# Attention and feed-forward kernel: waiting for VectorE's second copy only where its bank is written, that copy ahead of a reciprocal, and the third batch's rows moved within the last slots

**Profile.** The page is one execution under the profiler, slowest core; times in us unless marked ns, Lnnn a source line. Parts: engine busy times, 40 slices in busy tenths (PEclk is TensorE's granted clock), DMA queues, the critical chain, the costliest instruction groups (busy, mean ns, idle before and its releaser), DMA issues.

```text
span 262.5 us, 6451 instructions
## 1 busy us (share of the span) xinstructions
PE 250.0 (95%) x2474; PEld 184.4 (70%) x2474; DVE 188.0 (72%) x471; ACT 195.9 (75%) x483; POOL 176.7 (67%) x215
## 2 busy tenths in 40 slices
PE   7878999999999999999999999999999999998973
PEld 3456777777777767777777777777777786775863
DVE  1687778787787777667788767668877667677234
ACT  3788888888886868886887767896888657976320
POOL 1847888989767548787678448666588456864742
PEclk9999999999999999999999999999999999999987
DMA  6950000000000000000000000000000000000000
GB/s 173 262 168 0 2 2 0 2 2 1 2 0 2 1 4 0 2 0 2 2 0 22 0 4 1 2 0 2 2 0 24 0 2 1 2 0 4 18 5 20
DMA packets 5582, 4.87 MB, mean 19 GB/s; under 512 B 496, under 2 KB 4592, under 8 KB 5552
## 3 DMA queue, kind: packets, MB, share of 16 engines
q1 hardware_dynamic: 5440, 4.26, 6.2%
q10 hardware_dynamic: 112, 0.20, 0.4%
HBM read 3.93 MB, written 0.52 MB: 17 GB/s over the span
## 4 chain that ended last, share of the span: by engine, by line
PE 83%; DVE 9%; ACT 3%; DMA 2%; issue 1%; POOL 1%; POOLq 0%; DVEq 0%
PE pv_bank L760 19%; PE score_bank L730 16%; PE ptr_lo L747 11%; PE ptr_hi L766 5%; PE proj_bank L684 4%; PE ptr_lo L684 3%; DVE negmax L542 3%; PE proj_bank L686 3%; PE proj_bank L685 3%; PE pv_bank L684 2%; PE pv_bank L686 2%; PE pv_bank L685 2%; PE ptr_hi L781 2%; DMA x_sb<-in_x 2%; PE ptr_hi L789 2%
## 5 line engine op out<-in xcount | busy, mean ns | idle before, releaser
L256 POOL TENSOR_TENSOR probs<-probs,rden 128x512 f32<-128x512 f32 x125 | 127.7, 1040 | 62.4 <-DVE rden L547 58.5
L399 ACT ACTIVATE probs<-score_bank,negmax 128x512 f32<-128x512 f32 x128 | 87.9, 687 | 15.8 <-DVE negmax L542 14.1
L542 DVE TENSOR_REDUCE negmax<-score_bank 128x1 f32<-128x512 f32 x128 | 84.4, 681 | 1.0 <-PE score_bank L730 0.3
L557 DVE COPY probsT<-ptr_hi 128x512 f32<-128x512 f32 x63 | 42.9, 682 | 27.8 <-PE ptr_hi L747 27.3
L760 PE MATMUL pv_bank<-probsT,values 128*64 128x256 f32 x496 | 60.4, 385 | 0.0
L747 PEld LDWEIGHTS ptr_lo<-ident,probs 64*128 64x128 f32 x504 | 38.1, 138 | 18.0 <-issue 13.0
L747 PE MATMUL ptr_lo<-ident,probs 64*128 64x64 f32 x504 | 42.8, 225 | 2.2 <-DVE probs L552 1.0
L760 PEld LDWEIGHTS pv_bank<-probsT,values 128*64 128x64 f32 x496 | 32.8, 136 | 15.7
L747 PE MATMUL ptr_hi<-ident,probs 64*128 64x64 f32 x504 | 42.9, 225 | 0.0
L405 ACT ACTIVATE probsT<-ptr_lo 128x512 f32<-128x512 f32 x63 | 37.4, 593 | 3.3 <-PE ptr_lo L747 2.4
L747 PEld LDWEIGHTS ptr_hi<-ident,probs 64*128 64x128 f32 x504 | 38.1, 138 | 0.0
(11 more groups left out here) (157 smaller groups left out, 382.2 us busy)
## 6 DMA issues: line engine op xcount, KB each, us to landing
ctx_sb<-in_ctxT SPq DMA_DIRECT2D x1, 576.0 KB, 8.5
wq_sb<-in_Wq SPq DMA_DIRECT2D x2, 256.0 KB, 5.4
wo_sb<-in_Wo SPq DMA_DIRECT2D x1, 512.0 KB, 9.5
w_sb<-in_w SPq DMA_DIRECT2D x2, 256.0 KB, 7.5
wk_sb<-in_Wk SPq DMA_DIRECT2D x2, 192.0 KB, 5.4
wv_sb<-in_Wv SPq DMA_DIRECT2D x2, 192.0 KB, 5.6
x_sb<-in_x SPq DMA_DIRECT2D x1, 384.0 KB, 6.9
out<-out_sb SPq DMA_DIRECT2D x3, 128.0 KB, 2.3
```

Of the source, the lines that this page charges most:

```text
L256: nc.gpsimd.tensor_tensor(probs[:, u % 2, i, :], probs[:, u % 2, i, :], rden[:, u % 2, i:i + 1].to_broadcast([P, NK]), ALU.mult).then_inc( ...
L399: nc.scalar.activation(probs[:, u % 2, i, :], score_bank[i][:, :], ACT.Exp, bias=negmax[:, u % 2, i:i + 1], accum_out=den[:, u % 2, i:i + ...
L542: nc.vector.tensor_reduce(negmax[:, u % 2, i:i + 1], score_bank[i][:, :], AX_X, ALU.max, negate=True).then_inc(maxed, 1)
L557: nc.vector.tensor_copy(probsT[:, u % 2, :, :, cols(2 * qt + 1, DH)], src[:, :].rearrange("k (h t q) -> k h t q", h=2, t=KT)).then_inc(hi_ ...
```

**Starting point.**

| what | before |
|---|---|
| time, median of 3 runs | 263.31 us (263.28 to 264.36) |
| the profiled execution, its time | 264.34 us |
| the profiled execution, its span | 262.5 us |
| granted TensorE clock, mean | 0.99 of full speed |
| PE busy | 250.0 us (95%) |
| DVE / ACT / POOL busy | 188.0 / 195.9 / 176.7 us (72% / 75% / 67%) |
| chain that ended last | PE 83%, DVE 9%, ACT 3%, DMA 2%, issue 1%, POOL 1% |
| L557, VectorE's copies of `ptr_hi` | 63, 682 ns each |
| L547, VectorE's reciprocals | 128, 158 ns each |
| L256, GpSimd's normalising | 125, 1040 ns each |

**Computes.**

```python
x = x + xattn(layernorm(x), ctx)      # x (4, 256, 128), ctx (4, 512, 96)
#   q = x @ Wq; k = ctx @ Wk; v = ctx @ Wv          16 heads of 64
#   attn = softmax(q k^T / 8);  out = (attn v) @ Wo + bo
x = x + ffn(layernorm(x))
#   h = relu(t @ w1 + b1); y = t + h @ w2 + b2      128 -> 512 -> 128
#   layernorm(y) * gamma + beta
```

**Patch.** TensorE's wait for the second `ptr_hi` copy after the query projection is kept only in slots in which an instruction that follows writes `ptr_hi` or belongs to the batch's row work there; in slot 3 of a batch it is put directly ahead of the transposes that write that bank. In slots 2, 3, 4, 6, 7, 11, 15, 19, 23, 24, 27 and 30 the key projection (or in slot 30 what comes next) no longer stands behind it; the next slot's own wait for that copy stays. On VectorE the reciprocal of row tile 1 moves from ahead of that copy to behind it, in every slot. The function `finish_y` is split in two: for the third batch, the addition that empties the bank of the second layer moves from the end of slot 29 into slot 30, behind its first two row maxima, and the statistics of these rows move to the end of slot 30.

```diff
@@ -573,13 +573,15 @@
                     dve.wait_ge(tb2_made, fb * TT)
                 apply_norm(t_sb, x2, mv2, rs2, t, t_made)
 
-            def finish_y(fb):
+            def keep_y(fb):
                 dve.wait_ge(tb2_made, fb * TT + TT)
                 dve.wait_ge(y_done, fb + 1)
                 if fb > 0:
                     dve.wait_ge(y_centred, fb)
                 nc.vector.tensor_tensor(y_sb[:, :, :], y_bank(fb)[:, 0:NQ].rearrange("p (t d) -> p t d", t=TT),
                                         tb2[:, :, :], ALU.add).then_inc(y_made, 1)
+
+            def stats_of_y(fb):
                 dve.wait_ge(y_made, fb + 1)
                 for t in range(TT):
                     stats(st3, mv3, y_sb, t, ln3_stats, ln3_aggr, fb * TT + t)
@@ -615,6 +617,9 @@
                     row_max(u + 1, 1)
                 if u == 0:
                     keep_transposed(0, 1)
+
+                if u + 2 == UNITS:
+                    keep_y(LAST - 1)
                 if fb >= 0 and p == TT_SLOT:
                     norm2(fb, 0)
                     norm2(fb, 1)
@@ -626,10 +631,10 @@
                     keep_k_lo(2)
                 if more:
                     row_max(u + 1, 2)
-                    row_rden(u + 1, 1)
                 if u > 0:
                     keep_transposed(u, 1, ptr_hi if more else score_bank[3])
                 if more:
+                    row_rden(u + 1, 1)
                     row_max(u + 1, 3)
                     row_rden(u + 1, 2)
                 if u + 2 < UNITS:
@@ -644,8 +649,11 @@
                     stats1(g * TT, g * TT + TT)
                 if fb >= 0 and p in OUT_SLOTS:
                     residual(fb, p - OUT_SLOTS[0], ptr_hi)
-                if has_second_layer(u):
-                    finish_y(fb)
+                if has_second_layer(u) and fb < LAST - 1:
+                    keep_y(fb)
+                    stats_of_y(fb)
+                if u + 2 == UNITS:
+                    stats_of_y(LAST - 1)
 
             residual(LAST, 0, tail_wo_bank[0])
             norm2(LAST, 0)
@@ -864,7 +872,8 @@
                         pe.wait_ge(xT_lo_made, (u + 2) // PAIRS + 1)
                     project_q(u + 2, ptr_lo)
 
-                pe.wait_ge(hi_kept, 2 * u + 2)
+                if u < 2 or u in XT_SLOTS or fb >= 0 and (p in OUT_SLOTS or hidden_of(u) or has_second_layer(u)):
+                    pe.wait_ge(hi_kept, 2 * u + 2)
                 if u == 0:
                     value_piece(0, 0, 3, ptr_hi)
                 if u == 1:
```

**Effect.** New time over old: 0.9696, so faster.

| what | before | after |
|---|---|---|
| time, median | 263.84 us (263.28 to 264.40, 4 runs) | 255.97 us (255.25 to 256.10, 4 runs) |
| ratio after to before | | 0.9696 (95% interval 0.9663 to 0.9730) |
| span of the profiled execution | 262.5 us | 254.3 us |

A forecast was written before the change was run, and what follows sets the result against it. The prediction took the kernel as bound by TensorE (PE busy 95% of the span, 83% of the chain); 2.8, 0.6 and 0.7 us summed to 4.1, rounded down to 3.6, for 259.7 us, range 257.6 to 262.2.

The forecast's parts named there:

- the copy would come 0.2 us earlier everywhere: VectorE's second ptr_hi copy, every slot: about 0.2 us earlier, since the reciprocal no longer stands ahead of it.
- slots 11, 19 and 27: Slots where PE idled 0.20 us more for VectorE's copy; removing that was to give 0.6 us in all.
- the last slots: Slot 30's first VectorE copy stood behind addition and statistics: 1.05 us from removing them, addition's 0.43 us back, 0.7 us kept.
- rounded down to 3.6: The summed gain of 4.1 us was cut to 3.6 because PE may need part of the gap anyway.
- the size of one slot's gain: Crossing from query to key projection: half of 0.18 us counted, 0.1 us in some 28 slots, 2.8 us.
- a chain of VectorE, ScalarE and GpSimd: What slot 30 was said to be; the reason for keeping only 0.7 us there.
- The way to the other side: Reciprocal 0.5 us later delays GpSimd and PE's transposes, 0.1 us net in 28 slots: 265.5 us; chance of slower 0.06.

**Why the prediction had the direction right and less than half of the size.**

The prediction said that VectorE's second copy, and not TensorE, released the key projection in every slot; that the copy would come 0.2 us earlier everywhere; that this and the dropped waits were worth 0.1 us in 28 slots, 0.2 us more in slots 11, 19 and 27, and 0.7 us in the last slots; 4.1 us, rounded down to 3.6, for 259.7 us with a range of 257.6 to 262.2. Measured were 255.97 us, 7.9 us less than before (ratio 0.9696, interval 0.9663 to 0.9730), below the range.

A slot is one turn of the main loop, counted from the start of VectorE's first copy of `ptr_hi` in it to the same copy of the next turn; slots 1 to 30 took 221.69 us before and 214.22 us after. Plain slots are those that do nothing but projections (2 to 4, 6, 7, 15, 23 and 24). The change has three parts: the reciprocal behind the copy (the reorder), TensorE's wait dropped in twelve slots (the waits), and the third batch's addition and statistics moved into slot 30 (the rows).

**The main cause.** In slots 1 to 29 TensorE met a wait for VectorE's copy of the second tile, and the copy ended just too late: 0.10 to 0.15 us after the last query matmul had begun, and 0.42 us after it in slots 11, 19 and 27. The weight load of what came next then started 0.06 us after the copy's end, together with its own matmul, instead of 0.12 us ahead of it. This cost 0.17 to 0.20 us in plain slots and 0.20 to 0.23 us ahead of an output projection or a second layer. With the reciprocal moved behind the copy and nothing else changed, the copy ended 0.15 us before that matmul began, the load was hidden although the wait was still there, and slots 1 to 30 became 5.32 us shorter (258.87 us measured). Dropping the waits alone gave 3.75 us in these slots (259.29 us), moving the rows alone 0.81 us (262.6 us), all three 7.47 us. The single gains add up to 9.88 us, more than 7.47 us, because the reorder and the dropped waits both cure the plain slots (1.45 us) and slot 30 (0.57 and 0.79 us alone, 0.40 us in the full change). Taken out of the full change, the reorder is worth 3.13 us and the waits are worth 1.35 us; the full change without the rows was not run.

The Trainium skill, in "TensorE: Matmul & The Clock Gate", section "Part 2: What happens when you issue a matmul", says that TensorE pulls weight loads ahead of matmuls in flight (where the row groups do not conflict, or where the load goes to the background weight buffer), so that the next tile's weights load while this tile's matmul runs. The traces agree, though they do not tell the two cases apart: the loads run 0.12 us ahead, except behind a wait that ends late.

**The step that failed: the size of one slot's gain.** From the spacings of matmuls that nothing holds up (0.12 us instead of 0.20, 0.23 us instead of 0.33) the prediction had put one slot's loss at 0.18 us, and in the plain slots this is what was measured. It then counted only half of it, on the argument that TensorE might need part of the gap anyway. The trace of before spoke against that: in all 29 slots from 1 to 29 the next work started 0.05 to 0.06 us after the copy's end, whether the copy ended 0.10 us after the last query matmul had begun (slot 1) or 0.42 us after it (slot 27), which is what a released engine does and not one that has its own pace. The copy also came earlier than predicted: 3.18 us after the slot's start instead of 3.49 us, 0.31 us earlier and not 0.2, as the wait for the row sum that the reciprocal needs went with it. In the 25 slots from 1 to 28 without 11, 19 and 27 the gain was 4.52 us, where 0.1 us each makes 2.5 us. The 0.5 us by which the sum was rounded down, for the same reason, falls with it.

**Slots 11, 19 and 27.** The prediction had 0.2 us on top of the 0.1 us; the measured gain was 0.45 us each. There the copy ended later still, and TensorE lost 0.35 us at the crossing (0.47 us from the last query matmul to the next one instead of 0.12) and 0.10 us in the spacing behind it. The idle time of 0.20 us that the profile gave is only part of this, as it is counted from a modelled end of the last matmul. With all waits put back into the changed kernel these slots went from 6.64 us to 7.04 to 7.14 us, so here the dropped wait is the cause.

**The last slots.** The prediction had 0.7 us, and slots 29 and 30 gave 1.59 us. The move of the rows gave 1.01 us in slot 29, as read from the late start of the copy (1.05 us), but by itself lengthened slot 30 by 0.16 us. What was missed is that TensorE also waited in slot 30 for the second copy, ahead of the last batch's output projection, with 0.72 us of idle time, though the diff drops that wait: with the dropped waits alone slot 30 became 0.79 us shorter, with the reorder alone 0.57 us. The prediction held slot 30 for a chain of VectorE, ScalarE and GpSimd, and kept its gain small for that. The traces show TensorE instead: in every kernel the slot ended 3.97 us (to 0.01 us) after the start of this output projection, with no idle time of its matmuls listed in between. In us from the slot's start:

| kernel | second copy ends | output projection starts | slot 30 |
|---|---|---|---|
| before | 4.01 | 4.07 | 8.04 |
| the reorder alone | 3.45 | 3.50 | 7.47 |
| the waits alone | 4.01 | 3.28 | 7.25 |
| the rows alone | 4.17 | 4.22 | 8.20 |
| the waits and the rows | 4.17 | 3.68 | 7.65 |
| the reorder and the rows | 3.59 | 3.67 | 7.64 |
| all three | 3.59 | 3.67 | 7.64 |

The output projection starts behind the copy where its wait stands and the copy is late (in the kernel before, with the reorder alone and with the rows alone), and otherwise directly behind the values' matmuls. So with the rows moved either of the other two parts is enough, and the second adds nothing. The values' matmuls themselves start 1.40 us into the slot with the rows in the old place and 1.80 us with the rows moved, as the slot's first copy, from which it is counted, then comes earlier against TensorE's work; this takes back 0.40 us of slot 29's gain.

**The way to the other side.** The later reciprocal was to hold back GpSimd and through it TensorE's transposes. The reciprocal does start later, 3.78 us after the start of slot 15 instead of 3.41 us, 0.37 us later and not 0.5 us, but the cost that was feared for TensorE's transposes does not show: with the reorder alone no slot became longer but slot 19 and slot 0, by 0.04 us each.

**What lies outside slots 1 to 30.** Of the 8.3 us between the two profiled spans, 7.5 us lie in slots 1 to 30. The rest nets 0.8 us: the start was 0.75 us longer after (24.42 us), where the five kernels of the experiments lie between 23.3 and 24.1 us with no order by their edits, and the tail 1.56 us longer before, in an execution whose clock fell to the lower level there. The other six kernels had their tail in 15.6 us in their profiled executions. Whether the change has a part in this is open. Of 28 further executions of the three kernels that leave the third batch's addition in slot 29 (before, the reorder alone, the waits alone), eight had a mean granted clock of 0.989 to 0.991 and took some 1.4 us longer than the others of their kernel; of 20 executions of the four kernels that move it (the two of 341 and 1317 us left out), none had a mean below 0.996. So the move of the rows may keep the clock from falling in the tail. No run was made to tell this from chance. Two of the four executions of before in the measured times (264.36 and 264.40 us) have the time of the one whose profile shows the fall, 264.34 us; against the other two (263.28 and 263.31 us) the change gave 7.3 us, near the 7.5 us of the slots.

**What to carry to other kernels.**

Where an engine's next instruction starts at the same few hundredths of a microsecond after another engine's end in slot after slot, that end is the release, and the whole delay can be won, whatever the table of waits says; price it by the spacing of the same matmuls where nothing stands between them, and count it in full. On a kernel bound by TensorE, first see whether the awaited instruction can be moved ahead of a short one on its own engine: here one 0.16 us reciprocal decided some 0.2 us in nearly every slot, and with that done nine of the twelve dropped waits would have cost nothing. Check each wait that a diff drops for what stands behind it, in the odd last slots too.

**What the runs showed of the hardware that was not expected.**

A wait that ends 0.14 us after the preceding matmul began is not seen in the list of waits, and yet costs 0.18 us. For the kernel before, the list of TensorE's waits (engine, line, releaser, us in total, times, longest) has only these for the copy, of the weight loads and of their matmuls:

```profile
PEld proj_bank L684 <- DVE probsT L557: 1.2, 3, 0.4
PEld proj_bank L766 <- DVE probsT L557: 1.2, 1, 1.2
PE proj_bank L766 <- DVE probsT L557: 0.7, 1, 0.7
PE proj_bank L684 <- DVE probsT L557: 0.6, 3, 0.2
```

That is 1.3 us of idle time ahead of matmuls in four slots, and none in the other 26, while ending this wait earlier, by the reorder alone, made slots 1 to 30 5.32 us shorter. The loss has two parts: the crossing itself (0.20 instead of 0.12 us) and the unhidden weight load, which spreads the next two matmuls from 0.23 to 0.33 us. Ahead of a block of 16 small matmuls the second part is as large: in slot 25 the block from its start to the key projection took 1.81 us before (203.90 - 202.09) and 1.70 us after (199.63 - 197.93), with its first load at 197.81. Of before, then of after:

```profile
202.09 2.05 PE L766 MATMUL ptr_hi<-wo_sb,attnT 128*128 128x128 f32 x16
...
203.90 0.48 PE L684 MATMUL proj_bank<-ctx_hi,wk_hi 96*128 96x512 f32 x1
```

```profile
197.81 1.87 PEld L774 LDWEIGHTS ptr_hi<-wo_sb,attnT 128*128 128x128 f32 x16
...
197.93 1.95 PE L774 MATMUL ptr_hi<-wo_sb,attnT 128*128 128x128 f32 x16
...
199.63 0.47 PE L692 MATMUL proj_bank<-ctx_hi,wk_hi 96*128 96x512 f32 x1
```
